# Attention keys loaded feature-first, page by page, instead of gathered by row and transposed on TensorE

**Trace summary.** The page is one execution under the profiler, slowest core; times in us unless marked ns, Lnnn a source line. Parts: engine busy times, 40 slices in busy tenths (PEclk is TensorE's granted clock), DMA queues, the critical chain, the costliest instruction groups (busy, mean ns, idle before and its releaser), DMA issues.

```text
span 1477.4 us, 27429 instructions
## 1 busy us (share of the span) xinstructions
PE 1401.6 (95%) x8626; PEld 1141.6 (77%) x8626; DVE 799.7 (54%) x1522; ACT 766.7 (52%) x1978; POOL 688.8 (47%) x721
## 2 busy tenths in 40 slices
PE   2799999999999999999999999999999999999798
PEld 1578888887878888887878887887887888888664
DVE  7665455556565554456565544556665455555322
ACT  2465555555565555455565554556665545555311
POOL 6355444445544444555444444554444455544400
PEclk9899999999999999999999999999999999999899
DMA  6654444466554444566554455545554555444411
GB/s 252 232 187 135 146 143 147 152 220 214 175 150 145 145 150 154 173 202 197 168 165 143 153 160 174 174 163 185 178 174 147 166 174 173 126 140 139 138 36 57
DMA packets 82920, 238.27 MB, mean 161 GB/s; under 512 B 14848, under 2 KB 19584, under 8 KB 77472
## 3 DMA queue, kind: packets, MB, share of 16 engines
q0 software_dynamic: 41216, 134.38, 30.0%
q1 hardware_dynamic: 41664, 103.50, 20.2%
HBM read 221.05 MB, written 14.68 MB: 160 GB/s over the span
## 4 chain that ended last, share of the span: by engine, by line
PE 72%; issue 7%; POOL 7%; ACT 5%; DMA 4%; DVE 2%; POOLq 0%; ACTq 0%; DVEq 0%
PE psum L931 11%; PE psum L948 11%; PE psum L918 7%; PE psum L885 6%; PE psum L875 6%; PE psum L873 6%; POOL kv_sb L373 6%; PE psum L874 6%; PE psum L980 4%; DMA kv_sb<-kv,rows_now_sb 4%; PE psum L982 4%; PE psum L981 4%; ACT qrope_sb L444 2%; PE psum L1024 2%; PE psum L949 2%
## 5 line engine op out<-in xcount | busy, mean ns | idle before, releaser
L373 POOL DMA_INDIRECT kv_sb<-kv,rows_now_sb x512 | 570.1, 1113 | 228.2 <-issue 123.7
L713 DVE CUSTOM_DVE_ANT_0 sc_sb<-psum,mask_sb 128x544 f32<-128x544 f32 x256 | 185.4, 724 | 296.8 <-PE psum L949 285.6
L481 ACT COPY pT_sb<-psum 128x640 f32<-128x640 f32 x256 | 177.7, 694 | 218.7 <-PE psum L918 216.8
L931 PE MATMUL psum<-kv_sb,pT_sb 128*128 128x128 f32 x2048 | 273.9, 277 | 1.6 <-ACT pT_sb L481 1.6
L948 PE MATMUL psum<-kT_sb,qT_sb 128*128 128x512 f32 x512 | 263.5, 596 | 9.0 <-DVE bias_sb L713 9.0
L460 ACT COPY kT_sb<-psum 128x512 f32<-128x512 f32 x256 | 149.8, 585 | 219.9 <-PE psum L885 211.6
L931 PEld LDWEIGHTS psum<-kv_sb,pT_sb 128*128 128x128 f32 x2048 | 249.0, 192 | 8.1 <-ACT pT_sb L481 8.1
L487 ACT ACTIVATE probs_sb<-sc_sb,bias_sb 128x544 f32<-128x544 f32 x256 | 193.2, 755 | 54.7 <-DVE bias_sb L713 54.5
L341 POOL TENSOR_SCALAR varr_sb<-ssq_sb 128x10 f32<-128x10 f32 x32 | 7.2, 225 | 454.1 <-ACT qrope_sb L444 454.1
L949 PEld LDWEIGHTS psum<-kT_new_sb,qT_sb 128*128 128x128 f32 x512 | 97.6, 191 | 122.9 <-issue 122.9
L918 PE MATMUL psum<-ident_sb,probs_sb 128*128 128x128 f32 x1280 | 189.6, 279 | 0.0
(11 more groups left out here) (118 smaller groups left out, 1951.7 us busy)
## 6 DMA issues: line engine op xcount, KB each, us to landing
wq_in_sb<-wq SPq DMA_DIRECT2D x32, 1024.0 KB, 6.6
stage_sb<-wqkv SPq DMA_DIRECT2D x10, 1024.0 KB, 6.0
x_in_sb<-xT SPq DMA_DIRECT2D x32, 256.0 KB, 3.3
kv_sb<-kv,rows_now_sb POOLq DMA_INDIRECT x512, 5.2
stage_sb<-wo SPq DMA_DIRECT2D x8, 1024.0 KB, 5.1
acc_sb<-stream SPq DMA_DIRECT2D x32, 256.0 KB, 3.1
stream<-acc_sb SPq DMA_DIRECT2D x32, 256.0 KB, 2.8
rope_sb<-ropes SPq DMA_DIRECT2D x31, 256.0 KB
```

The source lines that it names most:

```text
L373: po.indirect_dma_start(out=kv[:, b, c, :], out_offset=None, in_=t["kv"], in_offset=bass.IndirectOffsetOnAxis(ap=rows_now[:, b, c:c + 1], ...
L481: nc.scalar.copy(pT[:, j % 2, :], psum[:, 512 * PT:512 * PT + PCOLS]).then_inc(s["pt_sb"], 1)
L713: nc.vector.tensor_tensor_reduce(out=sc[:, i % 2, :], in0=psum[:, 512 * SC:512 * SC + KEYS], in1=mask[:, i // GH % 2, :], scale=-SCALE, sc ...
L931: ins = mm(bank(O)[:, D * (j % HALF):D * (j % HALF + 1)], pT[:, j % 2, P * c:P * (c + 1)], vals, start=(c == 0), stop=(c == CH))
```

**Old kernel.**

| | before |
|---|---|
| median of the timed runs | 1481.09 us |
| span of the profiled execution | 1477.4 us |
| PE busy | 1401.6 us (95%) |
| DVE, ACT, POOL busy | 799.7, 766.7, 688.8 us |
| granted TensorE clock in each window from 60 to 1300 us | 1.00 |
| PE waits, total for the three greatest | 19.3, 10.0, 9.6 us |
| DMA: gathers by POOL (q0), all by SP (q1), share of 16 engines | 30.0%, 20.2% |
| DMA from 3.0 to 4.5 us, when only small rows move | share 0.22, 31 GB/s |
| GpSimd's indirect gather, 512 of them | 1113 ns each |

**Task.**

```python
# x (32, 32, 512); D = 128, HQ = 32 query heads, HK = 8 key heads
# k_cache, v_cache (64 pages, 32 rows, 8, 128); block_table (32, 16) names 16 pages of each sequence
q = _rope(_rmsnorm(x @ Wq.T, q_norm_w), pos)
k = _rope(_rmsnorm(x @ Wk.T, k_norm_w), pos)
v = x @ Wv.T
L = NPP * PSIZE                                     # 16 * 32 = 512
kc = k_cache[block_table].reshape(bsz, L, HK, D)
vc = v_cache[block_table].reshape(bsz, L, HK, D)
k_all = jnp.concatenate([kc, k], axis=1)            # 512 cached and 32 new keys
v_all = jnp.concatenate([vc, v], axis=1)
k_all, v_all = (jnp.repeat(a, rep, axis=2) for a in (k_all, v_all))
scores = jnp.einsum('bqhd,bkhd->bhqk', q, k_all) * SCALE
scores = jnp.where(valid[:, None, None, :], scores, -1e+30)
probs = jax.nn.softmax(scores, axis=-1)
o = jnp.einsum('bhqk,bkhd->bqhd', probs, v_all)
x = x + o.reshape(bsz, seqlen, HQ * D) @ Wo.T
```

**Patch.** The cached keys lie in HBM feature-first: for each page and group 128 rows (one a feature) of 256 bytes (two heads of 32 keys). One transfer a page puts them in SBUF as the score matmul reads them, so the key transposes, their ScalarE copies and their PSUM bank are gone. Of the 64 pages of a round, the 48 of sequences 1 to 3 are issued by SyncE, with a byte offset read from SBUF into a register, and the 16 of sequence 0 are gathered by GpSimd, with 128 row numbers each. The new keys take a seventeenth slot beside the 16 pages; the scores are two matmuls of 256 and 288 columns instead of 512 and 32. The values come four keys (4 KB) to a partition, one gather a sequence, so the probabilities are transposed with a stride of four. The new values are spread over the partitions by four VectorE copies a round instead of four transfers. The freed PSUM bank makes a second one for the outputs.

```diff
-        kT_new = sb("kT_new", [P, GH, P])
-        kv = sb("kv", [P, BT, CH, 2 * GH * D])
-        kT = sb("kT", [P, 2, L])
+        cache = sb("cache", [P, KCOLS + VCOLS])
+        kT = cache[:, 0:KCOLS].rearrange("p (b j c) -> p b j c", b=BT, j=SLOTS)
+        vals = cache[:, KCOLS:KCOLS + VCOLS].rearrange("p (b c n) -> p b c n", b=BT, c=CH)
...
+        PT, MA, MB = 2, 6, 7
+        O = (5, 4)
+        SC_AT = 512 - FRONT * PSIZE
...
+            def load_keys(m, batches, used=None):
+
+                for b in batches:
+                    _, pages = nc.values_load_multi_w_load_instructions(
+                        page_at[b:b + 1, :, :].rearrange("p g c -> p (g c)")[:, bass.ds(m * NPP, NPP)],
+                        engines=[mybir.EngineType.SP], min_val=0, max_val=(GROUPS * PAGES - 1) * PAGE_BYTES,
+                        skip_runtime_bounds_check_because="the block table names pages of the cache")
+                    if used is not None:
+                        sp.wait_ge(s["s_psum"], used * PAIRS + GH * (b + 1))
+                        sp.sem_inc(s["sync_waits"], 1)
+                    for j in range(NPP):
+                        sp.dma_start(kT[:, b, j, :].bitcast(U8), t["kt"].bitcast(U8)[bass.ds(pages[j], PAGE_BYTES)].rearrange("(d c) -> d c", d=D)
+                                     ).then_inc(s[f"k_in{b}" if b else "k_first"], 16)
+
+            sp.wait_ge(s["pages_ready"], 1)
+            load_keys(0, (0, 1))
+            sp.wait_ge(s["w_lo_done"], 3 * HALVES)
+            load_keys(0, (2, 3))
             sp.wait_ge(s["ropes_made"], 1)
             sp.dma_start(t["ropes"], ropes.rearrange("p t f d -> p (t f d)")).then_inc(s["ropes_out"], 16)
...
+            def load_round(m, i, keys=True, store=True, load=True, landing=(), late=()):
                 sp.wait_ge(s["x_lo_done"], m)
                 sp.dma_start(x_in[:], t["xT"][bass.ds(i, 1)].rearrange("a p k n -> p (a k) n")).then_inc(s["xt_in"], 16)
                 if store:
                     store_stream(m - 3, i + (TILES - 3))
-                if load:
-                    load_stream(m - 2, i + (TILES - 2))
                 load_deltas(m - 1)
                 for load_part, g, part in landing:
                     load_part(g, part)
+                if keys:
+                    load_keys(m - 1, (1,), m - 2)
+                if load:
+                    load_stream(m - 2, i + (TILES - 2))
                 sp.wait_ge(s["multiplied"], 3 * m)
                 sp.sem_inc(s["sync_waits"], 1)
                 sp.dma_start(rope[:].rearrange("p f d -> p (f d)"), t["ropes"][:, bass.ds(i * (4 * D), 4 * D)]).then_inc(s["rope_in"], 16)
-                load_values(m - 1)
+                if keys:
+                    load_keys(m - 1, (2,), m - 2)
+                for load_part, g, part in late:
+                    load_part(g, part)
+                if keys:
+                    load_keys(m - 1, (3,), m - 2)
...
-            def load_values(m):
-
-                sp.wait_ge(s["v_sb"], m + 1)
-                sp.sem_inc(s["sync_waits"], 1)
-                if not (isinstance(m, int) and m == 0):
-                    sp.wait_ge(s["pv_done"], m * PAIRS)
-                    sp.sem_inc(s["sync_waits"], 1)
-                for b in range(BT):
-                    sp.dma_start(v_new[0:S, b, :], v_nat[S * b:S * (b + 1), :]).then_inc(s["vnew_in"], 16)
...
-            def gather(n, first=False):
+            def gather_keys(m, pages):
+
+                for j in pages:
+                    po.indirect_dma_start(out=kT[:, 0, j, :], out_offset=None, in_=t["kt"].rearrange("(r c) -> r c", c=GH * PSIZE),
+                                          in_offset=bass.IndirectOffsetOnAxis(ap=key_rows_now[:, j:j + 1], axis=0)
+                                          ).then_inc(s["k_in0"], 16)
+
+            def gather_values(m, first=False):
                 for b in range(BT):
-                    if first:
-
-                        if b == 1:
-
-                            for part in range(3):
-                                cs = slice(512 * part, 512 * (part + 1))
-                                po.wait_ge(s["w_hi_done"], (part + 1) * HALVES)
-                                po.tensor_tensor(w_lo[:, :, cs], w_stages[part], w_hi[:, :, cs].bitcast(F32),
-                                                 ALU.subtract).then_inc(s["w_lo_done"], HALVES)
-                            po.wait_ge(s["w_lo_done"], 3 * HALVES)
-                        elif b == 2:
-                            inverse_root(1)
-                            po.wait_ge(s["ropes_out"], 16)
-                            po.wait_ge(s["multiplied"], 3)
-                    else:
-
-                        po.wait_ge(s[f"kv_used{b}"], n - 1)
+                    if not first:
+                        po.wait_ge(s[f"kv_used{b}"], m)
                         po.sem_inc(s["pool_waits"], 1)
-                    po.tensor_copy(rows_now[:, b, :], rows[:, bass.ds((n - 1) * (BT * CH) + b * CH, CH)]
-                                   ).then_inc(s[f"rows_now_in{b}"], 1)
-                    po.wait_ge(s[f"rows_now_in{b}"], n)
+                    po.tensor_copy(rows_now[:, b:b + 1], rows[:, bass.ds(m * BT + b, 1)]).then_inc(s[f"rows_now_in{b}"], 1)
+                    po.wait_ge(s[f"rows_now_in{b}"], m + 1)
                     po.sem_inc(s["pool_waits"], 1)
-                    for c in range(CH):
-
-                        po.indirect_dma_start(out=kv[:, b, c, :], out_offset=None, in_=t["kv"],
-                                              in_offset=bass.IndirectOffsetOnAxis(ap=rows_now[:, b, c:c + 1], axis=0)
-                                              ).then_inc(s[f"kv_in{b}"], 16)
-
-            gather(1, True)
-            inverse_root(2)
-            with po.Fori(2, ROUNDS) as n:
-                gather(n)
-                inverse_root(n + 1)
-            gather(ROUNDS)
+                    po.indirect_dma_start(out=vals[:, b, :, :].rearrange("p c n -> p (c n)"), out_offset=None, in_=t["vc"],
+                                          in_offset=bass.IndirectOffsetOnAxis(ap=rows_now[:, b:b + 1], axis=0)
+                                          ).then_inc(s[f"v_in{b}"], 16)
+
+            for part in range(3):
+                cs = slice(512 * part, 512 * (part + 1))
+                po.wait_ge(s["w_hi_done"], (part + 1) * HALVES)
+                po.tensor_tensor(w_lo[:, :, cs], w_stages[part], w_hi[:, :, cs].bitcast(F32),
+                                 ALU.subtract).then_inc(s["w_lo_done"], HALVES)
+            po.wait_ge(s["w_lo_done"], 3 * HALVES)
+            inverse_root(1)
+            po.wait_ge(s["ropes_out"], 16)
+            po.wait_ge(s["multiplied"], 3)
+            gather_values(0, True)
+
+            with po.Fori(0, ROUNDS - 1) as r:
+                po.wait_ge(s["s_psum"], r * PAIRS + GH)
+                po.sem_inc(s["pool_waits"], 1)
+                po.tensor_copy(key_rows_now[:], key_rows[:].rearrange("p g c -> p (g c)")[:, bass.ds((r + 1) * NPP, NPP)]
+                               ).then_inc(s["key_rows_in"], 1)
+                po.wait_ge(s["key_rows_in"], r + 1)
+                po.sem_inc(s["pool_waits"], 1)
+                gather_keys(r + 1, range(EARLY))
+                inverse_root(r + 2)
+                gather_keys(r + 1, range(EARLY, NPP))
+                gather_values(r + 1)
...
-                nc.scalar.copy(kT_new[:].rearrange("p h k -> p (h k)"), bank(MA, GH * P)).then_inc(s["kn_sb"], 1)
-
-            def keys(n, i):
-
-                act.wait_ge(s["kt_psum"], n * PAIRS + (i + 1))
-                nc.scalar.copy(kT[:, i % 2, :], bank(KT)).then_inc(s["kt_sb"], 1)
...
+            def spread_new_values(m, first=False):
+
+                v.wait_ge(s["v_sb"], m + 1)
+                if not first:
+                    v.wait_ge(s["pv_done"], m * PAIRS)
+                for b in range(BT):
+                    ins = nc.vector.tensor_copy(v_new[0:S, b, :], v_nat[S * b:S * (b + 1), :])
+                ins.then_inc(s["vnew_sb"], 1)
...
                 outputs(n, 1)
+                if not last:
+                    spread_new_values(n + 1)
                 low_outputs(n, 1)
...
-            def keys(n, i):
-
-                b, h = divmod(i, GH)
-                if h == 0:
-                    pe.wait_ge(s[f"kv_in{b}"], (n + 1) * (16 * CH))
-                pe.wait_ge(s["kt_sb"], n * PAIRS + i)
-                for c in range(CH):
-                    ins = nc.tensor.transpose(bank(KT)[:, P * c:P * (c + 1)], kv[:, b, c, D * h:D * (h + 1)], ident[:])
-                ins.then_inc(s["kt_psum"], 1)
...
-                                              probs[:, j % 2, P * c:P * (c + 1)], ident[:])
+                                              probs[:, j % 2, 0:L].rearrange("p (k c) -> p c k", c=CH)[:, c, :] if c < CH
+                                              else probs[:, j % 2, L:PCOLS], ident[:])
...
-            def values(n, j):
```

(100 more changed lines are left out.)

19 lines of the change are left out of this document (8 added, 11 removed).

**After the run.** New time over old: 0.949, so faster.

The changed kernel takes 1405.23 us (median of four runs, 1403.77 to 1408.51) against 1480.49 us for the kernel before on the same chip: a ratio of 0.949, interval 0.948 to 0.951. It is faster by 75 us.

A forecast was written before the change was run, and what follows sets the result against it. TensorE was taken to set the time: 1481 less up to 132 us for transposes and score cut, plus 60 us for waits, round ends and start, makes 1409. Predicted 1408 us, range 1362 to 1475.

The forecast's parts named there:

- the waits in the middle of a round: Between a pair's scores and probability transposes: about 2.4 us now just fits, other VectorE work delays TensorE, 1 us a round.
- the end of a round: Key transposes there also covered normalising the outputs and the split before the output projection: 0.7 us more.
- the start: Before the first round: it stands behind 64 page loads on SyncE, costing about 5 us.
- all 110 us: Key transposes on TensorE: four per pair hold it 0.43 us, 256 pairs, 110 us leave.
- the cut of the scores: Score matmuls on TensorE: 544 columns cost 0.91 us, 0.09 us less a pair, 22 us in all.
- SyncE's load: SyncE's new page loads: 48 cost 16 to 29 us a round, with register loads still inside 38 us.
- The strongest way to a slower kernel: SyncE page loads of 0.9 us or more: over 47 us a round, TensorE waits, about 1560 us; slower 0.19.
- The transfers: DMA queues: 256-byte rows take some 15 us of all 16 a round, beside 16 us for the rest; loaded ahead.

**Why the prediction was right, and where its terms were off.**

The forecast was 1408 us, and the kernel takes 1405. (Of its 32 rounds most have the same length, 41.9 us before and 38.8 after, from one output projection to the next. These are called plain; the others, above all those that also split weights, are longer.) The mechanism was right; of the terms of the sum, the waits in the middle of a round were put too large, the end of a round and the start too small, and they nearly cancelled. That the sum came within 3 us is in part luck.

- **Main cause: TensorE no longer transposes the keys.** TensorE is the bottleneck (95% busy before), and four transposes held it for 0.43 us, 256 times; the forecast counted all 110 us and then 22 us back for those at the end of a round. With transposes put back on TensorE alone, with no copy, transfer or wait behind them, the changed kernel takes 1467.3 instead of 1405.2 us: they are worth 62 us of the 75. The 13 us that are left lie within the cut of the scores (19 to 28) less the later start (8), so what went with the transposes on other engines, such as 150 us of ScalarE copies, shows no gain of its own.
- **The other cause: the cut of the score matmuls.** 256 and 288 columns hold TensorE for 0.92 us, 512 and 32 for 1.00. The forecast was 22 us. With the old cut, and the probabilities read without a stride as before the change (they then meet the values of other keys; the work is the same), the kernel takes 1424.2 us, 19 more. With the old cut and the new stride it takes 1433.2, 28 more: the stride of four makes a weight load take 198 instead of 141 ns, which is hidden behind a 288-column matmul and shows behind one of 32. The forecast did not see that the new cut also hides what the new value layout costs.
- **Waits in the middle of a round: 1 us a round was forecast, and plain rounds have none.** The way from scores to transposes over VectorE and ScalarE was put at about 2.4 us, and the forecast held that this only just fits into the shorter step and gives waits in every round. It does fit: the steps are 2.61 us, with no wait in them. What was forecast for each round occurs only where VectorE and ScalarE also split weights, and with it came half clock, which the forecast did not have: the time that the 31 rounds take beyond 31 plain ones rose from 15 to 29 us. This term was 32 us and came to about 14.
- **The end of a round: 0.7 us was forecast, 1.05 measured.** A step without projections shrank from 3.13 to 2.61 us, which makes 4.16 us less TensorE work in a round of eight, and the plain round shrank by 3.1. Two of the eight transposes stood beside a chain over VectorE, TensorE, ScalarE and VectorE, and taking them out left idle time instead. With the transposes put back, the stretch from the round's last values to the projection is 3.42 us, as without them. And shortening the chain pays: with the high parts projected first, so that VectorE's low part is needed only 16 matmuls later, the kernel takes 1394.2 us. This term was 22 us and is 33. (Plain rounds before the change run from 41.8 to 42.2 us; with 42.05 in place of 41.9 this term is 27 and the one above 19. The sum of the two is the same.)
- **The start: 5 us was forecast, 8 measured.** SyncE issues 64 pages in a row before the store of the rope factors and the load of the second tile's tokens, and TensorE waits 6.5 us for these. With 32 of the pages issued later the kernel takes 1397.1 us, and the wait is gone.
- **SyncE's load was inside its range.** 16 to 29 us a round were forecast, 23.8 measured. The strongest way to a slower kernel, 0.9 us a page, did not come: a page takes 0.47 to 0.51 us, and the 48 fit into a round of 38.8 us. Its price of 1560 us does not follow from its 47 us a round: 31 such rounds and the 163 us outside them in the kernel before make 1620.
- **The transfers cost less than feared.** The queue of SyncE was busy for 20.2% of 1477.4 us before and 37.4% of 1403.2 after, on all 16 engines: 226 us more for 1552 pages (128 small transfers of new values went in exchange), 0.15 us a page, an estimate of 9 us for the 64 of a round instead of 15. Per byte it is still dear: 32 KB in 0.15 us on 16 engines is 14 GB/s an engine, against 21.7 for that queue before (103.5 MB in 298 us). The Trainium skill, page DMA: Bandwidth & Descriptors, section "Why small descriptors are slow (HBM only)", puts the overhead of 256-byte descriptors at 27%, 3 cycles of 11, which makes 38% more time per byte. The two traces show 55% more, with all else that a small transfer costs in it, and the measurement decides. TensorE shows no wait for a page that SyncE loaded, so this was hidden; no run put a price on it.

What stays open: which wait to remove in the rounds that also split weights. The time beyond plain rounds was 11 us with the transposes back and 32 with the high parts first, so part of whatever TensorE saves is given back there. The trace of the changed kernel accounts for most of its 29 us: six waits of 1.75 us for the normalised outputs where plain rounds have 0.63 (7 us), three waits of 0.7, 2.8 and 3.6 us for VectorE behind the scores (7 us), and up to 10 us of half clock. That is a reading of the trace; no run removed one of them.

**What to carry to other kernels.**

Price work that you take off the bottleneck engine place by place, not by count: where it stands beside a chain over other engines, here at the end of a round, it is free already and taking it out gains next to nothing (0.2 us at most for two transposes of 0.49). A strided operand or an unhandy cut may be hidden by its neighbour; look at what comes just before a weight load before you change either. When loads are added to an engine that issues in order, look at the start too: 64 in front of one store and the next tile's tokens cost 8 us.

**What the runs showed of the hardware.**

A wait of TensorE can cost twice. In one round of the changed kernel it waited 3.55 us for VectorE, and then ran at half clock. Windows of that stretch (the last three columns are granted clock, DMA share and GB/s):

```profile
638.00:642.80 4.80, 1.28 (x12) 1.09 (x10) 4.54 (x9) 2.55 (x12) 0.34 (x1) 0.90 0.36 97
642.80:644.00 1.20, 1.16 (x3) 0.98 (x4) 1.17 (x3) 1.18 (x5) 0.00 (x0) 0.50 1.05 408
...
647.00:648.00 1.00, 1.00 (x6) 1.00 (x6) 0.76 (x3) 0.60 (x2) 0.99 (x1) 0.50 0.29 64
648.00:650.00 2.00, 2.00 (x13) 1.79 (x12) 1.09 (x2) 0.00 (x0) 1.39 (x3) 0.84 0.35 83
```

And PE's timeline in it:

```profile
642.84 1.22 PE L995 MATMUL psum<-cache_sb,qT_sb 128*128 128x256 f32 x2 [3.55 <-DVE bias_sb L762]
643.85 1.17 PE L996 MATMUL psum<-cache_sb,qT_sb 128*128 128x288 f32 x2
...
648.01 0.91 PE L995 MATMUL psum<-cache_sb,qT_sb 128*128 128x256 f32 x2
```

The step from 642.84 to 648.01 takes 5.17 us where others take 2.61: a granted clock of 0.50, 1.2 instead of 2.4 GHz, cost another 2.6 us. The mean granted clock is 0.974 in the changed kernel against 0.988 before, and the difference has two parts. At the start the changed kernel stands at half clock for 27 us from 44.4 to 71.8, the kernel before for 11 us from 43.2. From 110 to 1300 us the kernel before shows 1.00 throughout, and the changed kernel five stretches of half clock, 21 us in all, which cost it up to 10 us:

```profile
338.00:341.60 3.60, 3.60 (x9) 2.82 (x10) 1.72 (x4) 0.98 (x2) 1.97 (x5) 0.53 0.92 297
641.80:648.80 7.00, 5.96 (x22) 5.27 (x23) 5.25 (x14) 2.96 (x10) 3.68 (x4) 0.51 0.64 196
```

The other three, at 419.8, 740.8 and 979.6, have 3.6 us each. One of the five began in the wait of 3.55 us told above, the other four 0.6 to 1.6 us behind the start of matmuls that had waited 1.74 or 1.75 us for VectorE; two more such waits, and one of 2.83 us, were followed by none. The Trainium skill, page TensorE: Matmul & The Clock Gate, section "Part 1: The HAM clock gate", names the same two levels and says that activity releases the lower one; the trace agrees with that. Less work on the bottleneck engine made it wait more, and with the transposes put back, where the same places have waits of 1.58 us, no half clock stands between 110 and 1300 us. So a part of the clock was lost with the work.

Two smaller things were not expected: the slower weight load with a stride of 16 bytes (198 against 141 ns, median of 1280 each), and that loads whose addresses come from registers are not clearly dearer to issue in a row than static ones: 0.47 to 0.51 us for a page within a round and 0.59 in the first row of 64, where each of the four static transfers of the new values took 0.61. Those were of another shape, so this is no like-for-like price.
